# Moving the later modulation vectors behind the first sequence's step product and scan

## The edit

`gate_mm.0` goes from ahead of `b_dtmm.0` to behind `b_z.1`. `mod_set.0` goes from ahead of `b_w.0` to behind `b_scan.0`. `b_xs.0` goes behind `b_gate.1` on ScalarE. Idle products are added around the early steps; one is removed, ahead of `gate_mm`. All else keeps its order; the lines rewrapped but otherwise equal are left out below.

```diff
     "tensor": """
-        mod_mm.0@0+18~0 b_T0.0@1+5~1 outer_mm.0@0 b_x.0@2+1~2 b_z.0@3 b_T0.1@4 b_T0.2@5 gate_mm.0@6+1~6 b_dtmm.0@3
-        b_x.1@0 b_x.2@2 b_z.1@3 b_dtmm.1@0 b_z.2@1 b_dtmm.2@2 b_rows1.0@0 b_cols1.0@0+25~7 b_rows1.1@1 b_rows2.0@0+2~7
-        b_rows1.2@2 b_cols2.0@0+15~7 b_cols1.1@1 b_T0.3@0+7~7 q_proj0.0@3 b_rows2.1@1 b_cols1.2@2 b_x.3@5 q_proj1.0@6
-        b_z.3@2 b_cols2.1@1+10~0 b_rows2.2@0 b_dtmm.3@5 v_proj0.0@3 b1_mm.0@1 v_proj1.0@2 q_proj1.1@4 q_proj0.1@6
+        mod_mm.0@0+18~0 b_T0.0@1+5~1 outer_mm.0@0 b_x.0@2+1~2 b_z.0@3 b_T0.1@4+1~7 b_T0.2@5+1~7 b_dtmm.0@3+7~7
+        b_x.1@0+2~7 b_x.2@2+1~7 b_z.1@3 gate_mm.0@6 b_dtmm.1@0+2~7 b_z.2@7 b_dtmm.2@2 b_rows1.0@0 b_cols1.0@0+30~7
+        b_rows1.1@1 b_rows2.0@0+2~7 b_rows1.2@2 b_cols2.0@0+19~7 b_cols1.1@1 b_T0.3@0+11~7 q_proj0.0@3 b_rows2.1@1
+        b_cols1.2@2 b_x.3@5 q_proj1.0@6 b_z.3@2 b_cols2.1@1+14~0 b_rows2.2@0 b_dtmm.3@5 v_proj0.0@3 b1_mm.0@1
...
-        q_proj0.2@2 s_mm0.0@4 b_cols1.3@0 b_rows2.3@0+20~1 q_proj1.2@6 qT_mm1.1@2 kT_mm1.1@3 kT_mm0.1@1 b1_mm.1@4
+        b_rows1.3@0 qT_mm0.0@2 s_mm1.0@6 q_proj0.2@2 s_mm0.0@4 b_cols1.3@0+4~1 b_rows2.3@0+20~1 q_proj1.2@6 qT_mm1.1@2
...
     "scalar": """
         table_gelu.0 half_tanh.0 table_exp.0 b_ln0.0 b_rstd0.0 b_h.0 b_ln0.1 b_rstd0.1 b_ln0.2 b_rstd0.2 table_gelu.0
-        b_tanh.0 b_gate.0 b_dt.0 b_decay.0 b_tanh.1 b_xs.0 b_tanh.2 b_dt.1 b_decay.1 b_gate.1 b_dt.2 b_gate.2
+        b_tanh.0 b_gate.0 b_dt.0 b_decay.0 b_tanh.1 b_tanh.2 b_dt.1 b_decay.1 b_gate.1 b_xs.0 b_dt.2 b_gate.2
...
     "vector": """
         silu_set.0 b_stats.0 consts_set.0 b_aggr.0 b_xn0.0 mod_first.0 b_stats.1 b_aggr.1 b_stats.2 b_aggr.2 b_xn0.1
-        b_xn0.2 b_h.1 b_stats.3 outer_set.0 b_h.2 vec_set.0 mod_set.0 b_w.0 b_a.0 b_scan.0 b_aggr.3 b_g.0 b_w.1 b_a.1
+        b_xn0.2 b_h.1 b_stats.3 outer_set.0 b_h.2 vec_set.0 b_w.0 b_a.0 b_scan.0 mod_set.0 b_aggr.3 b_g.0 b_w.1 b_a.1
```

More of the change, by code:

```diff
@@ L57 @@
     "tensor": """
-        mod_mm.0@0+18~0 b_T0.0@1+5~1 outer_mm.0@0 b_x.0@2+1~2 b_z.0@3 b_T0.1@4 b_T0.2@5 gate_mm.0@6+1~6 b_dtmm.0@3
-        b_x.1@0 b_x.2@2 b_z.1@3 b_dtmm.1@0 b_z.2@1 b_dtmm.2@2 b_rows1.0@0 b_cols1.0@0+25~7 b_rows1.1@1 b_rows2.0@0+2~7
-        b_rows1.2@2 b_cols2.0@0+15~7 b_cols1.1@1 b_T0.3@0+7~7 q_proj0.0@3 b_rows2.1@1 b_cols1.2@2 b_x.3@5 q_proj1.0@6
-        b_z.3@2 b_cols2.1@1+10~0 b_rows2.2@0 b_dtmm.3@5 v_proj0.0@3 b1_mm.0@1 v_proj1.0@2 q_proj1.1@4 q_proj0.1@6
-        b_cols2.2@0+6~2 v_proj0.1@1 v_proj1.1@3 qT_mm1.0@2 kT_mm1.0@0 kT_mm0.0@3 b_rows1.3@0 qT_mm0.0@2 s_mm1.0@6
@@ new lines @@
+        b_x.1@0+2~7 b_x.2@2+1~7 b_z.1@3 gate_mm.0@6 b_dtmm.1@0+2~7 b_z.2@7 b_dtmm.2@2 b_rows1.0@0 b_cols1.0@0+30~7
+        b_rows1.1@1 b_rows2.0@0+2~7 b_rows1.2@2 b_cols2.0@0+19~7 b_cols1.1@1 b_T0.3@0+11~7 q_proj0.0@3 b_rows2.1@1
+        b_cols1.2@2 b_x.3@5 q_proj1.0@6 b_z.3@2 b_cols2.1@1+14~0 b_rows2.2@0 b_dtmm.3@5 v_proj0.0@3 b1_mm.0@1
+        v_proj1.0@2 q_proj1.1@4 q_proj0.1@6 b_cols2.2@0+6~2 v_proj0.1@1 v_proj1.1@3 qT_mm1.0@2 kT_mm1.0@0 kT_mm0.0@3
+        b_rows1.3@0 qT_mm0.0@2 s_mm1.0@6 q_proj0.2@2 s_mm0.0@4 b_cols1.3@0+4~1 b_rows2.3@0+20~1 q_proj1.2@6 qT_mm1.1@2
@@ new lines @@
+        kT_mm1.1@3 kT_mm0.1@1 b1_mm.1@4 qT_mm0.1@2 pT_mm11.0@5 pT_mm10.0@1 b_cols2.3@0 s_mm0.1@2 pT_mm00.0@4
+        pT_mm01.0@1 oT_mm1.0@5 oT_mm0.0@1 q_proj0.3@4 s_mm1.1@0 q_proj1.3@6 wo_mm.0@2 qT_mm0.2@3 v_proj0.2@4
+        c_rows.0@0 pT_mm01.1@1 pT_mm00.1@2 v_proj1.2@5 kT_mm0.2@4 v_proj0.3@1 kT_mm1.2@5 pT_mm10.1@4 s_mm0.2@2
+        qT_mm1.2@0 pT_mm11.1@5 c_cols.0@4 s_mm1.2@6 oT_mm1.1@5 oT_mm0.1@0 c_up2.0@4 c_up0.0@2 wo_mm.1@0 kT_mm0.3@6
+        c_up1.0@7 qT_mm1.3@1 pT_mm01.2@0 c_rows.1@5 kT_mm1.3@6 qT_mm0.3@1 pT_mm00.2@4 pT_mm10.2@2 pT_mm11.2@7
@@ new lines @@
+        s_mm0.3@0 c_down.0@2 oT_mm0.2@6 oT_mm1.2@7 s_mm1.3@5 q_proj1.4@2 c_cols.1@7 wo_mm.2@4 q_proj0.4@0 c_up0.1@7
+        c_rows.2@5 c_up1.1@6 c_up2.1@2 pT_mm00.3@3 v_proj1.3@4 pT_mm01.3@6 c_down.1@7 oT_mm0.3@6 pT_mm10.3@4
+        pT_mm11.3@7 v_proj0.4@2 q_proj0.5@0 oT_mm1.3@7 q_proj1.5@2 c_cols.2@7 wo_mm.3@5 qT_mm0.4@0 kT_mm0.4@1
+        c_up0.2@7 c_up2.2@0 c_up1.2@1 c_rows.3@5 s_mm0.4@2 qT_mm1.4@6 v_proj1.4@4 kT_mm1.4@0 c_down.2@1 s_mm1.4@6
+        v_proj0.5@1 c_cols.3@5 v_proj1.5@4 q_proj1.6@2 kT_mm0.5@1 c_up2.3@5 c_up0.3@0 qT_mm0.5@4 q_proj0.6@6
@@ new lines @@
+        pT_mm01.4@4 c_up1.3@1 qT_mm1.5@2 pT_mm10.4@3 pT_mm00.4@4 pT_mm11.4@0 c_down.3@5 s_mm0.5@0 kT_mm1.5@3
+        oT_mm1.4@5 oT_mm0.4@4 s_mm1.5@2 q_proj0.7@6 q_proj1.7@0 qT_mm0.6@5 wo_mm.4@4 qT_mm1.6@6 v_proj1.6@7 kT_mm0.6@2
+        pT_mm01.5@3 v_proj0.6@4 kT_mm1.6@6 pT_mm00.5@7 pT_mm10.5@5 pT_mm11.5@2 c_rows.4@3 s_mm0.6@0 oT_mm0.5@7
+        oT_mm1.5@2 s_mm1.6@5 wo_mm.5@2 qT_mm0.7@0 v_proj0.7@3 kT_mm0.7@2 v_proj1.7@1 kT_mm1.7@7 qT_mm1.7@4 c_rows.5@2
+        c_cols.4@3 s_mm0.7@5 pT_mm00.6@7 pT_mm01.6@1 pT_mm10.6@4 pT_mm11.6@3 c_up0.4@7 s_mm1.7@0 oT_mm1.6@4 oT_mm0.6@2
@@ L82 @@
+        c_cols.5@5 c_up2.4@4 wo_mm.6@2 pT_mm01.7@6 c_up1.4@0 c_rows.6@5 pT_mm00.7@2 c_up0.5@6 pT_mm11.7@1 pT_mm10.7@7
+        c_up2.5@3 oT_mm0.7@2 oT_mm1.7@4 c_cols.6@5 c_up1.5@1 wo_mm.7@4 c_up0.6@1 c_rows.7@4 c_down.4@6 c_up2.6@3
+        c_up1.6@6 c_cols.7@4 c_down.5@5 c_up0.7@4 c_up2.7@5 c_up1.7@3 c_down.6@6 c_down.7@3""",
     "scalar": """
         table_gelu.0 half_tanh.0 table_exp.0 b_ln0.0 b_rstd0.0 b_h.0 b_ln0.1 b_rstd0.1 b_ln0.2 b_rstd0.2 table_gelu.0
-        b_tanh.0 b_gate.0 b_dt.0 b_decay.0 b_tanh.1 b_xs.0 b_tanh.2 b_dt.1 b_decay.1 b_gate.1 b_dt.2 b_gate.2
+        b_tanh.0 b_gate.0 b_dt.0 b_decay.0 b_tanh.1 b_tanh.2 b_dt.1 b_decay.1 b_gate.1 b_xs.0 b_dt.2 b_gate.2
```

## The program it belongs to

```python
mod = silu(c) @ wmod                            # 6 vectors: sa, ca, ga, sb, cb, gb
ga, gb = sign(ga) * max(|ga|, 0.25), the same for gb
h = layernorm(x) * (1 + ca) + sa
# mixer: x_in = tanh(h W_x), z = sigmoid(h W_z), dt = sigmoid(step product + b_dt)
#        a = exp(-softplus(dt)); s_t = a_t s_{t-1} + (1 - a_t) x_t
#        y = layernorm(s * z) * gamma + beta + h
x = x + ga * y
h = layernorm(x) * (1 + cb) + sb
x = x + gb * ffn(h)                             # two layers: local attention and gated FFN
```

## Where the time went without the edit

| | |
|---|---|
| time, median of 3 (lowest to highest) | 196.17 us (195.88 to 196.36) |
| the profiled execution's own time | 197.83 us |
| its span, core 0 (the slowest) | 196.0 us |
| spans of cores 1 to 7 | 193.6, 193.7, 193.6, 194.3, 195.7, 193.7, 194.2 us |
| core 0: busy TensorE, VectorE, ScalarE, GpSimd | 93%, 89%, 83%, 57% |
| granted TensorE clock, 12 to 16 us: core 0, core 5, each other core | 0.57, 0.58, 1.00 |
| VectorE busy 12 to 16 us: core 0, core 1 | 3.27, 3.72 us |
| VectorE busy 25 to 50 us: core 0, core 1 | 23.79, 23.84 us |
| chain that ended last, 0 to 60 us: DMA of `wmods` | 10.9% of it |

### Its profile

The page is one execution under the profiler, slowest core; times in us unless marked ns, Lnnn a source line. Parts: engine busy times, 40 slices in busy tenths (PEclk is TensorE's granted clock), DMA queues, the critical chain, the costliest instruction groups (busy, mean ns, idle before and its releaser), DMA issues.

```text
span 196.0 us, 5709 instructions; the slowest of 8 cores (193.6 to 196.0 us)
## 1 busy us (share of the span) xinstructions
PE 183.2 (93%) x1978; PEld 145.0 (74%) x1978; DVE 174.1 (89%) x382; ACT 163.1 (83%) x496; POOL 112.3 (57%) x113
## 2 busy tenths in 40 slices
PE   7979778997899999999999999999999999999992
PEld 5568456774688778888877878687878878797670
DVE  2868989999999899979999999899999889887785
ACT  5648649998998988999799759999999989999630
POOL 1002548798997979996039596597299990030000
PEclk9979999999999999999999999999999999999999
DMA  3999350020200002000000200220000202000011
GB/s 94 237 231 248 137 162 0 0 57 0 54 7 0 5 0 57 3 0 3 2 3 2 54 3 0 57 55 0 3 3 0 60 0 57 0 3 0 3 55 54
DMA packets 4909, 8.37 MB, mean 43 GB/s; under 512 B 1041, under 2 KB 2706, under 8 KB 4882
## 3 DMA queue, kind: packets, MB, share of 16 engines
q1 hardware_dynamic: 4594, 7.89, 15.6%
q10 hardware_dynamic: 288, 0.13, 0.2%
HBM read 5.40 MB, written 0.52 MB: 30 GB/s over the span
## 4 chain that ended last, share of the span: by engine, by line
PE 74%; DVE 16%; DMA 3%; issue 2%; SPq 2%; ACT 1%; DVEq 0%
PE ps L565 8%; PE ps L530 8%; PE ps L489 7%; PE ps L521 6%; PE ps L615 5%; PE ps L546 4%; PE ps L467 4%; DMA wmods<-in_wmod 3%; PE ps L590 3%; PE ps L592 3%; PE ps L591 3%; PE ps L469 3%; PE ps L468 3%; PE ps L426 3%; PE ps L503 3%; PE ps L550 2%
## 5 line engine op out<-in xcount | busy, mean ns | idle before, releaser
L765 ACT ACTIVATE prob<-ps,nmax 128x128 f32<-128x128 f32 x128 | 45.0, 388 | 1.1 <-DVE nmax L1081 1.1
L1311 POOL TENSOR_TENSOR prob<-prob,lrec 128x1024 f32<-128x1024 f32 x13 | 25.5, 1967 | 18.5 <-DVE lrec L1088 18.4
L1307 POOL TENSOR_TENSOR qk_u<-qk_u,rn 128x512 f32<-128x512 f32 x29 | 31.1, 1097 | 2.7 <-DVE qk_u L1124 1.7
L765 ACT ACTIVATION_READ_ACCUMULATOR prob<-ps,nmax 128x1 f32 x128 | 29.2, 228 | 0.0
L1298 POOL TENSOR_TENSOR qk_u<-qk_u,qk_w 128x1024 f32<-128x1024 f32 x11 | 26.2, 2379 | 3.4 <-DVE qk_w L1117 3.4
L1081 DVE TENSOR_REDUCE nmax<-ps 128x8 f32<-128x1024 f32 x16 | 19.5, 1217 | 1.7 <-PE ps L521 1.6
L1107 DVE TENSOR_TENSOR qk_u<-ps,rot 128x1024 f32<-128x1024 f32 x16 | 19.4, 1213 | 0.8 <-ACT qk_sq L703 0.8
L1117 DVE TENSOR_TENSOR qk_w<-ps,rot 128x1024 f32<-128x1024 f32 x16 | 19.4, 1214 | 0.0
L489 PE MATMUL ps<-idf,qk_u 128*128 128x128 f32 x128 | 18.9, 277 | 0.4 <-ACT V L710 0.4
L1068 DVE TENSOR_REDUCE ss<-qk_sq 128x16 f32<-128x1024 f32 x16 | 19.2, 1201 | 0.0
L703 ACT ACTIVATE qk_sq<-ps 128x1024 f32<-128x1024 f32 x16 | 16.7, 1044 | 2.9 <-PE ps L469 2.7
(11 more groups left out here) (148 smaller groups left out, 502.2 us busy)
## 6 DMA issues: line engine op xcount, KB each, us to landing
V<-V SPq DMA_DIRECT2D x16, 128.0 KB, 2.4
wq<-in_wqkv SPq DMA_DIRECT2D x2, 768.0 KB, 6.8
w1s<-in_w SPq DMA_DIRECT2D x2, 341.0 KB, 12.5
x_row<-in_x SPq DMA_DIRECT2D x4, 128.0 KB, 3.5
X<-in_xT SPq DMA_DIRECT2D x1, 512.0 KB, 7.3
wos<-in_wo SPq DMA_DIRECT2D x1, 512.0 KB, 10.7
outT<-X SPq DMA_DIRECT2D x4, 128.0 KB, 1.9
w2s<-in_w SPq DMA_DIRECT2D x1, 384.0 KB, 10.9
```

The source lines that it names most:

```text
L765: last = f(prob[:, t, h, :], ps[:, bank_of[f"s_mm{t}", u] + h // 4, o], ACT.Exp, bias=nmax[:, t, h:h + 1], accum_out=lsum[:, t, h:h + 1])
L1307: g.tensor_tensor(x, x, r, ALU.mult).then_inc(sig[f"{'qk'[which]}_unit{t}"], 1)
L1311: g.tensor_tensor(prob[:, t], prob[:, t], lrec[:, t, :].unsqueeze(2).broadcast_to([128, HEADS, 128]), ALU.mult).then_inc(sig[f"s_norm{t}"], 1)
```

## Timing with the edit

Change in run time: +1.1%.

The kernel after is slower, by about one per cent. Its median of 6 runs is 198.63 us against 196.13 us before (6 runs); the ratio, of the means, is 1.011, interval 1.0079 to 1.014. I had predicted 194.9 us.

A forecast was written before the change was run, and what follows sets the result against it. Core 0's first 50 us were taken as VectorE-bound behind the late weight load. Of the 2.4 us between cores about half was counted (1.1 us at the first normalisation), slow cores 196.0 to about 194.8; predicted 194.9 us, range 193.7 to 196.0.

The forecast's parts named there:

- the slowest of them: Slowest cores, those late for the weight load: span forecast to go from 196.0 to about 194.8 us.
- The forecast for the cores that had the load in time: Cores with the load in time: span forecast to go from about 193.7 to 194.7 us.
- what the undisturbed cores lose: Cores whose wait the modulation filled: forecast to lose that, going from about 193.7 to 194.7 us.
- The first normalisation: VectorE on core 0: first normalisation forecast near 19.2 us instead of 20.30, 1.1 us gained, reaching the end nearly whole.
- the small operations, forecast from 13.5 to 15.2 us: VectorE's 14 modulation operations, between scan 0 and sequence 0's gate: start near 13.5, end near 15.2 us.
- The case that the prediction put strongest against itself: Modulation and added products behind it hold up second and third sequence by another 1.5 us: 196.8 us; slower given 0.08.
- the early start: Core 0: step product near 10.4 us, two tanh passes end near 12, first scan input near 12.0 instead of 14.21.
- The late load no longer holds up the first sequence: TensorE: step product put ahead of the load's products, forecast to run near 10.4 us instead of 11.97.
- The added idle products behind the first normalisation: TensorE: the added idle products were forecast to fall mostly into its gaps; no size given.

## Looking back

### Why the prediction was wrong

The prediction was 194.9 us, faster; measured were 198.63 us against 196.13, ratio 1.011. In what follows the late load is the DMA of the weights of the four later modulation vectors; an undisturbed core is one on which the granted clock did not fall behind it (six of eight in the profiled execution of before); the first scan input is VectorE's first operation for the scan of sequence 0 (L1035), and the stretch runs from there to the first normalisation (L1015).

**Main cause.** The 14 small VectorE operations on the modulation cost next to nothing where they stood before. They filled the wait for the first scan input, 11.08 to 12.81 us on an undisturbed core, where the scan input's own operand was ready at 12.63 us and the scan input started at 12.72. The change puts them behind the scan, where VectorE has work without a gap, and leaves 1.46 us of idle time where they were. The stretch grew from 5.22 to 7.32 us, the same on every core: 1.87 us are the operations in their new place, the rest is the wait for their products. The kernel passed these 2.1 us on to the end. With these operations and their reader on ScalarE moved, and TensorE's order and idle products left as before, the stretch was 7.06 us and the ratio 1.0111.

**The second cause, hidden behind the first.** On TensorE the products for those operations, and added idle products, went ahead of the second step product, which runs 3.37 us behind the first one in place of 2.1 us; with the order alone, without the added idle products, it was 2.83 us. With TensorE's new list, idle products included, and the small operations back in their old place, the stretch was 6.66 us and the ratio 1.0094. Putting only VectorE back would therefore hardly mend the kernel, and leaving out the clamp, half of the small operations (0.89 us), took only 0.44 us off the stretch.

**Step that failed: a span taken for the time, and the wrong base.** The prediction worked with the spans of the cores and put the slowest of them, 196.0 us, down to about 194.8; 194.9 was then given as the time. But the time is about 1.8 us more than the slowest span (1.74 to 1.84 us in every execution timed beside the experiments). The 196.0 us looked like the median time of 196.17 us and was not: that execution took 197.83 us, 1.7 us more. The median execution of before had a slowest span near 194.3 us, so most of the delay that the change was to remove was not in the measured time. (In 20 executions timed later the slowest span was 195.2 us by the median, and more of the delay was in them.) The forecast for the cores that had the load in time, 194.7 us, gives a time of 194.7 + 1.8 = 196.5 us: by its own spans the prediction should have said no gain, and rather a little slower.

**Step that failed in size: what the undisturbed cores lose.** The mechanism was named, that the modulation filled their wait too; its price was put at 1.0 us, from about 193.7 to 194.7 us. They went to 195.2 to 196.5 us, median 195.75: 2.0 us. Two terms were mis-sized. The first normalisation was put near 19.2 us and came at 19.46 to 20.75 us, because the small operations, forecast from 13.5 to 15.2 us, ran from 14.23 to 16.10 us: the products that feed them ended at 14.19 us, and with their waits they took 1.9 us, not 1.7. And on the undisturbed cores it had been at 17.71 to 18.55 us before, not 20.30; even the predicted 19.2 us was more than 1 us worse than most of them. The case that the prediction put strongest against itself, the modulation and the added products holding up the second and third sequence, is the one that came.

**Step that failed: the early start.** The first scan input was to come near 12.0 us in place of 14.21. It came at 12.14 to 13.43 us, median 12.64. On the undisturbed cores it had come at 12.49 to 13.33 us, median 12.68, so there nothing was gained: the step product waits for the second of two tanh passes on ScalarE, which must free its PSUM bank. On a core after, ScalarE's table load (8.88 us, 1.28 long) ends just ahead of the first pass (10.18 us), the second ends at 10.84 us, and the step product starts at 10.89 us, or at 10.87 us on a core of a kernel with no idle products ahead of it. The moved products had taken a gap that was there anyway.

**What was right, and how far.** The late load no longer holds up the first sequence. In the four profiled executions with TensorE's old order 15 of 32 cores waited for it, 0.15 to 1.24 us; in the four with the new order none did. After, the step product runs at the high clock (0.70 us in place of 1.16). Against the late core the first normalisation did come sooner on seven of eight cores, though by 0.2 to 0.8 us and not by 1.1. The added idle products behind the first normalisation did fall into gaps: 6.76 and 6.77 us to the low half of the first layer input. But a core with a low clock is not gone with the load. Three of five executions of after had one (clock 0.991, 196.7 to 196.9 us, where the undisturbed cores of the profiled execution ended near 195.7), and they have no trace. In two variants with TensorE's new list (the clamp left out; the small operations put back) one core each had a granted clock of 0.58 and 0.68 at 46 to 50 us, and needed 170.4 us from the first layer input to the end in place of about 169.0. Another core of the first had 0.55 and 0.59 at 8 to 12 us, and its first scan input came at 14.11 us, as late as on the late core of before. Why the clock fell in these places was not tried.

VectorE takes its instructions in the order of its list. The Trainium skill says so of three engines (page "PSUM — Partial Sum Buffer", section "Engine vs sequencer instructions": their queues "are strict FIFO"). The trace agrees: the gate operation of sequence 0 (L1047), whose inputs were there when the scan ended at 14.09 us, started at 16.26 us, behind the 14 operations that it does not need.

### What to carry to other kernels

Small operations that stand in a wait can cost next to nothing, as these did; before they are moved, look at what fills the wait then, and what they stand in front of at the new place. A span is not the time: take their difference (here 1.8 us) before a forecast of one is given as the other. Check the profiled execution's own time against the median: where it lies above by as much as one wait is long, that wait is not in every execution, and the undisturbed cores of the same profile show what the others have. When a step moves, look also at what its end sets free (a PSUM bank), and test two moves each by itself: here each alone had most of the cost, and undoing one would have shown little.

### What the runs showed of the hardware

Two VectorE operations with two operands in SBUF took 0.34 or 0.35 us longer when they started while GpSimd's addition of sequence 0 ran, and the change only moved this from one to the other. Before, the gate operation (L1047) of sequence 0 took 0.74 us while GpSimd's addition ran (13.62 to 14.65 us); after, it took 0.39 us, and the second scan took 1.03 us in place of 0.69 while GpSimd's addition ran (17.00 to 17.77 us). GpSimd, core 4 of the kernel after:

```profile
17.00 0.77 POOL L1319 TENSOR_TENSOR X<-X,work 128x256 f32<-128x256 f32 x1 [15.97 <-ACT work L676]
```

The Trainium skill has a rule on this (page "SBUF — State Buffer", section "SBUF: two separate sides"): VectorE operations with two SBUF inputs and GpSimd operations that read SBUF share one pair of ports, and whichever starts first keeps it for the whole instruction. The scan has two SBUF inputs and started 0.29 us behind GpSimd's addition. By that rule it would have waited the 0.48 us to the addition's end (an estimate from the two rows); it took 0.34 us longer, so the trace agrees in kind and less in size. The kernel without the clamp shows the other order, on core 0 (the scan is L1028 there, the addition L1306):

```profile
16.70 0.69 DVE L1028 TENSOR_TENSOR_SCAN work<-work 128x256 f32<-128x256 f32 x1
16.82 1.10 POOL L1306 TENSOR_TENSOR X<-X,work 128x256 f32<-128x256 f32 x1 [15.79 <-ACT work L676]
```

The scan started 0.12 us ahead of the addition and took its 0.69 us; the addition took 1.10 us in place of 0.77. So the one that starts second is the one that takes longer, as the rule has it. No run changed this by itself.

A late load did not always bring a low clock. In the profiled execution of before, core 0 waited 1.24 us for the modulation weights and core 5 0.42 us, and their granted clock in 12 to 16 us was 0.57 and 0.58; core 4 waited 0.70 us, its clock stayed at 1.00, and it ended at 194.3 us beside 196.0 and 195.7 us.
